# Complex-state attention on pairs of frames, with quadrant sums and table work placed by step

## The chip, the cores and the metric

The kernel runs on the eight cores of one Trainium2 chip, one element of the batch on each core. The metric is the time on the device of the slowest core, in microseconds. Engines are named as the profile names them: PE is TensorE, DVE is VectorE, ACT is ScalarE, POOL is GpSimd, SP is SyncE, which only issues DMAs here.

## What is computed

The model is an audio tower of four layers; the change touches the first attention alone. Its core in the reference:

```python
q, k, v = ((x @ w.T + b).reshape(batch, length, H, DQKV) for w, b in ...)   # H = 8 heads, DQKV = 32
kv = jnp.einsum('blhi,blhj->blhij', k, v)
mag = jnp.abs(phazor)
ph = (phazor / mag * jnp.exp(-mag)).astype(jnp.complex64)
prog = jnp.power(ph[None], t)
filt = prog * phazor_init[None]
conv = ifft(fft(filt, 2 * length) * fft(kv, 2 * length))[:, :length]
conv_with_past = conv + last[:, None] * prog[None] * ph[None, None]
out_h = jnp.einsum('blhi,blhij->blhj', q, conv_with_past.real)
out = out_h.reshape(batch, length, H * DQKV) @ wout_w.T + wout_b
```

So each head has 32 x 32 complex states, and each state is a linear recurrence over the 367 frames with a factor of its own: a decay `r` times a turn `unit`. A frame's output is the real part of the states, weighted with q and summed over i.

## The kernel before

Lanes lie on the 128 partitions: a tile holds four columns j of v by 32 rows i of k, so that a head has `TILES` = 8 tiles. The frames are cut into `SPANS` = 8 spans of `SPAN` = 46. A step n is one span c of one head h, n = 8 h + c, so there are 64 steps (`steps`), and two heads are a pair that shares one table.

The turn is taken out of the recurrence, so that what is scanned decays by the real `r` alone. In one step:

- GpSimd's `drive` (L704) multiplies u = k v with the drive table of 46 entries into `state`, real and imaginary part (128 x 736). `state` holds all spans of two heads.
- VectorE scans the real part and the imaginary part, 8 x (2 + 46) = 384 elements each, into PSUM (L807). `turn` (L778) multiplies with the turn table, real part only: the products of both parts. The carry (L813) turns the last state of the span into the first two terms of the next span. `make_u` (L771) makes one u of a later head, `LEAD` = 12 tiles ahead. `with_q` (L787) multiplies the sum of the previous step by q.
- TensorE's `add_parts` (L520) adds the two products of `turn` with the identity as weights, into `Z_BANK`; `fill_v` (L511) spreads v over the lanes from three bf16 parts, which TensorE and ScalarE split off by turns (L494, L501, L504, L608). `sum_rows` (L535) sums over i with `row_pick`, four column groups of the array side by side.
- ScalarE reads k and q (L613, L619), lays the decays (L626), and makes the products of the large table levels tile by tile (L130) and of the drive table (L145).
- GpSimd also builds the tables of the next pair: `TurnTables` doubles the entries 1, 2, 4, ... to 46. The products of levels 16 and 32 come from ScalarE; the sums (L123, L124, L151) are its own. The table of the first head is built in the stage ahead (`tokenize`), that of the second head on VectorE at the start of this stage.

Every engine has its own queue, written out by hand step by step, and executes it in order; semaphores tie the queues. Names end in what they count: `scanned`, `turned`, `z_ready`, `q_done`, `drive_done`.

## Time and profile before

| what | value |
|---|---|
| time, two runs | 700.91 and 731.34 us, median 716.12 us |
| profiled execution, time | 706.94 us |
| its span on the slowest core | 705.1 us |
| spans of the eight cores | 695.0 to 705.1 us |
| PE, DVE busy | 534.9 us (76%), 529.7 us (75%) |
| ACT, POOL busy | 306.9 us (44%), 238.4 us (34%) |
| the changed stage, scans | from 42.8 to about 274.5 us |

Busy shares are of the whole span, over stages that have different limits. What the change is worth has to be read from its stage. Durations in the timeline are of single instructions, which overlap on an engine at their ends; the pitch from start to start is what a queue of them costs.

### The profile page before, as it was taken

Reading aid. Unit: us, or ns where it says so; the run is one execution under the profiler, and the core shown is the slowest. Engines: PE = TensorE matmul, PEld = TensorE weight load, DVE = VectorE, ACT = ScalarE, POOL = GpSimd, SP = SyncE. Lnnn points to the kernel's source line nnn. Section 1 sums busy time; section 2 is a strip of 40 time slices with the busy share of each in tenths; the row PEclk is TensorE's granted clock in tenths of the full one; section 3 lists DMA queues with packets and bytes.
Section 4 is the critical chain, followed back from the end, with each engine's and each line's share of the span. In section 5 each row is a group of like instructions: output and inputs, shape, how many; then the busy total and the mean of one; then the engine's idle time right before and its main releaser. Section 6 shows DMA issues by size and latency. Waiting matters only on the chain. (4 is left out here: it accounts for less than half of the span.)

```text
span 705.1 us, 7479 instructions; the slowest of 8 cores (695.0 to 705.1 us)
## 1 busy us (share of the span) xinstructions
PE 534.9 (76%) x2298; PEld 293.4 (42%) x2298; DVE 529.7 (75%) x977; ACT 306.9 (44%) x678; POOL 238.4 (34%) x261
## 2 busy tenths in 40 slices
PE   5866667776666776898288889999799366668997
PEld 3423222332222333555043446777544211126776
DVE  6679999999999997654999995478352799933311
ACT  4356444544430000605455661443124498865442
POOL 6896693593753600200456660122200000000000
PEclk9869999799996869986578888899778755558999
DMA  5300000000000000740000000000330000000000
GB/s 124 123 0 0 0 0 1 0 1 1 0 1 0 0 0 1 229 153 0 1 1 0 0 1 1 1 1 1 108 133 1 0 1 0 1 0 1 1 1 11
DMA packets 8122, 15.90 MB, mean 23 GB/s; under 512 B 3889, under 2 KB 6674, under 8 KB 7314
## 3 DMA queue, kind: packets, MB, share of 16 engines
q1 hardware_dynamic: 8082, 15.42, 7.0%
q8 instruction: 18, 0.29, 0.2%
q14 instruction: 22, 0.18, 0.1%
HBM read 15.23 MB, written 0.19 MB: 22 GB/s over the span
## 5 line engine op out<-in xcount | busy, mean ns | idle before, releaser
L520 PE MATMUL ps<-phz_state,ident 128*128 128x368 f32 x256 | 111.6, 565 | 21.5 <-DVE phz_z L787 20.4
L704 POOL TENSOR_TENSOR phz_state<-phz_u,phz_drive 128x736 f32<-128x736 f32 x64 | 101.3, 1612 | 44.8 <-DVE phz_u L771 41.7
L807 DVE TENSOR_TENSOR_SCAN ps<-ps,phz_state 128x384 f32<-128x384 f32 x128 | 115.4, 948 | 0.1
L520 PEld LDWEIGHTS ps<-phz_state,ident 128*128 128x128 f32 x256 | 50.2, 217 | 61.5 <-issue 32.1
L1795 PE MATMUL ps<-wave_wav,wave_pick 128*32 128x367 f32 x256 | 42.8, 818 | 33.9 <-ACT wave_wav L1818 33.9
L1144 POOL TENSOR_TENSOR ssm_h<-ssm_u,ssm_b_lane 128x734 f32<-128x734 f32 x32 | 51.7, 1618 | 31.9 <-ACT ssm_b_lane L1124 25.7
L511 PE MATMUL ps<-phz_v_parts,phz_to_lanes 96*128 96x367 bf16 x64 | 22.1, 359 | 53.0 <-DVE phz_u L771 53.0
L778 DVE TENSOR_TENSOR phz_state<-ps,phz_turn 128x736 f32<-128x736 f32 x64 | 59.2, 925 | 2.2
L1218 DVE TENSOR_TENSOR_SCAN ssm_h<-ps,ssm_h 128x734 f32<-128x734 f32 x32 | 54.0, 1688 | 1.6 <-POOL ssm_h L1144 1.1
L1077 PE MATMUL ps<-ssm_hc,ident 128*128 128x367 f32 x128 | 55.1, 564 | 0.0
L1304 PEld LDWEIGHTS ps<-moe_w,moe_hid 128*128 128x128 f32 x384 | 45.7, 194 | 3.9 <-issue 0.8
L1304 PE MATMUL ps<-moe_w,moe_hid 128*128 128x128 f32 x384 | 45.9, 277 | 0.3 <-DVE moe_acc L1456 0.3
L1294 PE MATMUL ps<-normed,moe_w 128*128 128x367 f32 x128 | 43.9, 488 | 0.5 <-DVE normed L402 0.5
L1907 POOL MEMSET win_mask<- 128x256 f32 x1 | 0.3, 312 | 125.3 <-issue 125.3
L130 ACT ACTIVATE phz_prod<-phz_turn 128x32 f32<-128x32 f32 (+1 forms) x192 | 41.5, 308 | 2.0 <-POOL phz_turn L124 1.9
L1347 ACT ACTIVATE moe_hid<-ps,moe_b 128x367 f32<-128x367 f32 x64 | 33.6, 563 | 19.9 <-PE ps L1294 19.1
L511 PEld LDWEIGHTS ps<-phz_v_parts,phz_to_lanes 96*128 96x128 bf16 x64 | 6.2, 101 | 84.5 <-DVE phz_u L771 73.3
L771 DVE SCALAR_TENSOR_TENSOR phz_u<-ps,phz_vb,phz_k_rep 128x367 f32<-128x367 f32 x64 | 37.3, 592 | 4.3 <-PE ps L511 4.3
L1795 PEld LDWEIGHTS ps<-wave_wav,wave_pick 128*32 128x32 f32 x256 | 9.6, 158 | 66.0 <-ACT wave_wav L1818 42.5
L1812 ACT ACTIVATE wave_wav<-wave_idx,wave_minus_pi 128x2208 f32<-128x2208 int32 x16 | 34.2, 2135 | 6.1 <-DVE wave_idx L1872 6.1
L787 DVE TENSOR_TENSOR phz_z<-ps,phz_q_rep 128x368 f32<-128x368 f32 x64 | 34.1, 533 | 2.7 <-PE ps L520 2.7
L608 ACT CAST phz_v_parts<-ps 32x367 bf16<-32x367 f32 x24 | 10.9, 455 | 54.6 <-PE ps L504 47.1
(427 smaller groups left out, 994.7 us busy)
## 6 DMA issues: line engine op xcount, KB each, us to landing
moe_w<-in_moe_w SPq DMA_DIRECT2D x4, 2048.0 KB
...
```

The lines of the kernel that those rows point to most:

```text
L130: ins = self.nc.scalar.activation(self.products(c, m)[:, :, tile, :], self.turn[:, :, tile, 0:m], ACT.Copy, scale=self.turn[:, c, tile, n ...
L520: ins = nc.tensor.matmul(g.ps[:, Z_BANK, 0:TILES * SPAN].rearrange("p (a c) -> p a c", c=SPAN), g.ident[:, :], state[h % 2][:, part, c, :, ...
L704: ins = nc.gpsimd.tensor_tensor(state[h % 2][:, :, c, :, TERMS:], u[h % 2][:, :, c * SPAN:(c + 1) * SPAN].unsqueeze(1).broadcast_to(shape) ...
L771: stt(u[h % 2][:, t, 0:FRAMES], g.ps[:, v_bank(n), 0:FRAMES], g.vbias[:, n:n + 1], k_rep[h % 2][:, :], ALU.add, ALU.mult).then_inc(u_done, 1)
L778: tt(state[h % 2][:, :, c, :, TERMS:], scanned_state()[:, :, :, TERMS:], g.turn_tab[pair % TABLES][:, :, side * TILES:(side + 1) * TILES, ...
L807: nc.vector.tensor_tensor_scan(g.ps[:, STATE_BANK + part, 0:SCANNED], decays(h), mine, 0.0, ALU.mult, ALU.add).then_inc(scanned, 1)
L1077: ins = nc.tensor.matmul(g.ps[:, Y_BANKS[k], 0:FRAMES], g.ident[:, :], hc[st % RING][:, k, :], start=(st == 0), stop=(st == states - 1))
L1144: nc.gpsimd.tensor_tensor(h[st % 4][:, :, :], u[:, :, :], b_lane[st % RING][:, :].unsqueeze(1).broadcast_to([DIM, parts, FRAMES]), ALU.mul ...
L1218: nc.vector.tensor_tensor_scan(flat, d_a[st % sides], flat, 0.0, ALU.mult, ALU.add).then_inc(scanned, 1)
L1294: nc.tensor.matmul(g.ps[:, k, 0:FRAMES], w.w1[:, e, k * DIM:(k + 1) * DIM], x[:, 0:FRAMES], start=True, stop=True).then_inc(up_ready, 1)
L1304: ins = nc.tensor.matmul(out, hid[e % 2][:, k, c * DIM:(c + 1) * DIM], w.w2[:, e, k, :], start=(k == 0), stop=(k == inner - 1))
L1795: ins = nc.tensor.matmul(g.ps[group * rows:(group + 1) * rows, SUM_BANK, 0:FRAMES], g.wave_pick[:, part, n * rows:(n + 1) * rows], wav[b % ...
```

## The change

- Two frames are one block. GpSimd's `drive` multiplies u as before, into one of two buffers `driven`; new `add_blocks` on TensorE adds the two frames of a block into a bank, eight products of 64 x 64 (4 quadrants of the array x 2 frames, 184 columns each, f32). `add_parts` likewise becomes eight products of 64 x 64. A quadrant takes lanes 0 to 63 or 64 to 127 and puts them on the same half (x = 0, direct) or on the other one (x = 1, crossed).
- The two frames of a block are summed, and the state is scanned by blocks: two scans of 2 x 4 x (2 + 23) = 200 elements. `turn` reads each block's state twice, for both frames, with 736 elements as before. The carry is two instructions and stands after `make_u`, directly ahead of the next scan.
- What a block does not hold (a frame's own term, and that of the frame before in odd frames) is added apart: `near_keys` on GpSimd, four small products per group of four heads (`sum_same`, `sum_last`), `multiply_v` and `multiply_last_v` on VectorE, and four products into the projection's bank at the end.
- The turn table is doubled on its even entries only (23 of them, levels 1 to 16, all on GpSimd); the odd entries come from the even ones by one product (ScalarE, `odd_products_by_tile`) and one sum (GpSimd, `make_odd`). The drive table has products of 23 entries per tile (ScalarE, `drive_tiles`) and sums per head (`make_drives`); two DMAs per head move the crossed halves (`cross`).
- v is spread over the lanes by an f32 product with repeated weights (`v_lanes`), which ScalarE lays for each head (`lay_v`); the splitting into three parts is gone. `LEAD` is 10.
- The table pieces of GpSimd and ScalarE are placed by step in their loops.

```diff
+    def odd_products_by_tile(self, tiles):
         for tile in tiles:
             for c in range(2):
+                at = self.mine.start + tile
+                ins = self.nc.scalar.activation(self.in_block(self.prod[c], 0)[:, :, tile, :], self.even[:, :, tile, :], ACT.Copy,
+                                                scale=self.g.next[:, c, at:at + 1])
         return ins
+    def odd_sums(self):
+        return self.combine(self.odd[:, 0], self.odd[:, 1], *(self.in_block(self.prod[c], 0) for c in range(2)))
...
+    def drive_sums(self):
+        a, b = (self.prod[c].rearrange("p k (s x t) c -> p k s x t c", x=2, t=TILES // 2) for c in range(2))
+        return self.combine(self.drive[:, :, 0], self.drive[:, :, 1], a, b)
+LEVELS = (1, 2, 4, 8, 16)
...
+            done, tables = Steps(pool, table_step), TurnTables(nc, g, 0)
+            tables.begin(done)
+            for n in LEVELS:
+                done(tables.level(n, done))
+            tables.carries()
+            first = TurnTables(nc, g, 0, slice(0, 1))
             pool.wait_ge(decays_ready, 1)
-            tables.carries()
+            done(first.odd_products())
+            done(first.odd_sums())
+            done(first.drive_products())
...
+            def cross(h):
+                pair, side = divmod(h, 2)
+                sp.wait_ge(drives_ready, h + 1)
+                drive = g.drive_tab[pair % TABLES]
+                sp.dma_start(drive[0:HALF, side, :, CROSSED], drive[HALF:DIM, side, :, UNCROSSED]).then_inc(crossed[h % 2], 16)
+                sp.dma_start(drive[HALF:DIM, side, :, CROSSED], drive[0:HALF, side, :, UNCROSSED]).then_inc(crossed[h % 2], 16)
+            cross(0)
+            cross(1)
             dma_loads(sp, g, later_loads)
+            for h in range(2, HEADS):
+                cross(h)
...
+                nc.tensor.matmul(g.ps[:, v_bank(n), 0:FRAMES], g.v_lanes[h % 2][:, t, :], g.normed[:, 0:FRAMES],
+                                 start=True, stop=True).then_inc(v_filled, 1)
+            def add_blocks(n):
+                pe.wait_ge(drive_done, n + 1)
+                wait_from(pe, scanned, n)
+                for p in range(STRIDE):
+                    for x in range(2):
+                        for side in range(2):
+                            rows = slice(side * HALF, (side + 1) * HALF)
+                            to = 1 - side if x else side
+                            ins = nc.tensor.matmul(rows_of_blocks()[to * HALF:(to + 1) * HALF, x, :, :, TERMS:], g.ident[rows, rows],
+                                                   driven[n % 2][rows, :, x * HALF_TILES:(x + 1) * HALF_TILES, p:SPAN:STRIDE], start=(p == 0),
+                                                   stop=(p == STRIDE - 1))
+                ins.then_inc(paired, 1)
 
             def add_parts(n):
-                h, c = divmod(n, SPANS)
                 pe.wait_ge(turned, n + 1)
                 wait_from(pe, q_done, n)
                 for part in range(2):
-                    ins = nc.tensor.matmul(g.ps[:, Z_BANK, 0:TILES * SPAN].rearrange("p (a c) -> p a c", c=SPAN),
-                                           g.ident[:, :], state[h % 2][:, part, c, :, TERMS:],
-                                           start=(part == 0), stop=(part == 1))
+                    for x in range(2):
+                        out = g.ps[:, CROSSED_BANK if x else Z_BANK, 0:HALF_TILES * SPAN]
+                        for side in range(2):
+                            rows = slice(side * HALF, (side + 1) * HALF)
+                            to = 1 - side if x else side
+                            ins = nc.tensor.matmul(out[to * HALF:(to + 1) * HALF, :].rearrange("p (a c) -> p a c", c=SPAN),
+                                                   g.ident[rows, rows], back[n % 2][rows, x, part, :, :], start=(part == 0),
+                                                   stop=(part == 1))
                 ins.then_inc(z_ready, 1)
...
+            add_blocks(0)
             for n in range(steps):
                 h, c = divmod(n, SPANS)
+                if n + 1 < steps:
+                    add_blocks(n + 1)
+                add_parts(n)
                 if n + LEAD + 1 < LANE_TILES:
                     fill_v(n + LEAD + 1)
...
                 if c == 1 and h + 2 < HEADS:
                     fill_k(h + 2)
...
+                if c == 3 and h + 1 < HEADS:
                     fill_q(h + 1)
+                if c == 5 and h % HEAD_GROUP == 0:
+                    fill_v_rep(h // HEAD_GROUP)
+                if h % HEAD_GROUP == HEAD_GROUP - 1:
+                    if c == 5:
+                        sum_same(h // HEAD_GROUP)
+                    if c == 7:
+                        sum_last(h // HEAD_GROUP)
...
+            pe.wait_ge(last_out, 2)
+            for group in range(2):
+                nc.tensor.matmul(g.ps[:, KQ_BANK, 0:FRAMES], g.wout_rows[:, group, :], near_same[:, group, :],
+                                 start=(group == 0), stop=False)
+                nc.tensor.matmul(g.ps[:, KQ_BANK, 1:FRAMES:STRIDE], g.wout_rows[:, group, :], near_last[:, group, :],
+                                 start=False, stop=False)
             pe.wait_ge(out_copied, 2)
...
+            def odd_tiles(pair, tiles):
+                act.wait_ge(levels_ready, pair)
+                TurnTables(nc, g, pair).odd_products_by_tile(tiles).then_inc(odd_made, 1)
+            def drive_tiles(pair, side, tiles):
+                act.wait_ge(odd_ready, pair + 1)
+                TurnTables(nc, g, pair).drive_products_by_tile([side * TILES + t for t in tiles]).then_inc(drives_made, 1)
+            second = TurnTables(nc, g, 0, slice(1, 2))
+            read_k(0)
             act.wait_ge(pads_set, 1)
             spread_decay(0)
...
             read_k(1)
...
+            second.odd_products_by_tile(range(HALF_TILES))
             read_q(0)
...
+            second.odd_products_by_tile(range(HALF_TILES, TILES)).then_inc(odd_made, 1)
             spread_decay(1)
...
+            for n in range(steps):
+                h, c = divmod(n, SPANS)
+                pair, at = divmod(n, 2 * SPANS)
+                if c == 0 and h + 2 < HEADS:
+                    lay_v(h + 2)
+                if c == 1 and 1 <= h < HEADS - 1:
+                    spread_decay(h + 1)
+                if c == 1 and h + 2 < HEADS:
                     read_k(h + 2)
...
+                if c == 3 and h + 1 < HEADS:
                     read_q(h + 1)
...
+                if c == 5 and h % HEAD_GROUP == 0:
+                    read_v_rep(h // HEAD_GROUP)
+                if c == 6 and h == HEAD_GROUP:
                     copy_out(0)
...
+                if n < 4:
+                    drive_tiles(0, 1, range(2 * n, 2 * n + 2))
+                if pair + 1 < HEADS // 2:
+                    if 4 <= at < 7:
+                        odd_tiles(pair + 1, range((at - 4) * 5, PAIR if at == 6 else (at - 3) * 5))
+                    if at >= 8:
+                        side, i = divmod(at - 8, 4)
+                        drive_tiles(pair + 1, side, range(2 * i, 2 * i + 2))
...
+                    pool.wait_ge(crossed[h % 2], 32 * (h // 2 + 1))
+                wait_from(pool, paired, n - 1)
                 shape = [DIM, 2, TILES, SPAN]
+                nc.gpsimd.tensor_tensor(
+                    driven[n % 2][:, :, :, :], u[h % 2][:, :, c * SPAN:(c + 1) * SPAN].unsqueeze(1).broadcast_to(shape),
+                    g.drive_tab[pair % TABLES][:, side, :, DIRECT:CROSSED + 1, :, :].rearrange("p k x a c -> p k (x a) c"),
+                    ALU.mult).then_inc(drive_done, 1)
...
+            def start_levels(pair, last):
+                tables = TurnTables(nc, g, pair)
+                wait_from(pool, turned, 2 * (pair - TABLES + 1) * SPANS)
+                tables.begin(done)
+                for n in LEVELS[:last]:
+                    done(tables.level(n, done))
+            def make_odd(pair):
+                pool.wait_ge(odd_made, 1 + 3 * pair)
+                return TurnTables(nc, g, pair, slice(0 if pair else 1, 2)).odd_sums().then_inc(odd_ready, 1)
+            def make_drives(pair, side):
+                if pair or side:
+                    pool.wait_ge(drives_made, 4 * (2 * pair + side))
+                TurnTables(nc, g, pair, slice(side, side + 1)).drive_sums().then_inc(drives_ready, 1)
+            place = Steps(pool, near_step)
+            make_drives(0, 0)
+            start_levels(1, 3)
+            for n in range(steps):
+                h, c = divmod(n, SPANS)
+                pair, at = divmod(n, 2 * SPANS)
+                drive(h, c)
+                builds, follows = pair + 1 < HEADS // 2, pair + 2 < HEADS // 2
+                coming = TurnTables(nc, g, pair + 1)
+                if n == 0:
+                    make_odd(0)
+                if n == 1:
+                    near_keys(0)
+                if n == 4:
+                    make_drives(0, 1)
+                if n == 9:
+                    near_factors()
+                if n == 10:
+                    near_weights(0, g.init[:, 0, :])
+                if n == 11:
+                    near_weights(1, near_re[:, :])
+                if builds:
+                    if at == 0:
+                        done(coming.level_products(8))
+                    if at == 1:
+                        done(coming.level_sums(8))
+                    if at == 3:
+                        done(coming.level_products(16))
+                        coming.level_sums(16).then_inc(levels_ready, 1)
+                    if at == 7:
+                        make_odd(pair + 1)
+                    if at == 8:
+                        done(coming.carries())
+                    if at == 12:
+                        make_drives(pair + 1, 0)
+                if pair and at == 2:
+                    make_drives(pair, 1)
+                if follows:
+                    if at == 11:
+                        start_levels(pair + 2, 1)
+                    if at in (13, 15):
+                        rise = 2 if at == 13 else 4
+                        done(TurnTables(nc, g, pair + 2).level(rise, done))
+                if c == 6 and h + 1 < HEADS:
+                    near_keys(h + 1)
...
+            def scan(n):
+                for x in range(2):
+                    ins = nc.vector.tensor_tensor_scan(
+                        g.ps[:, STATE_BANK, x * SCANNED:(x + 1) * SCANNED],
+                        decays[n // SPANS % 2][:, x, :, :, :].rearrange("p k a c -> p (k a c)"),
+                        g.ps[:, BLOCK_BANK + x, 0:SCANNED], 0.0, ALU.mult, ALU.add)
+                ins.then_inc(scanned, 1)
             def turn(n):
                 h, c = divmod(n, SPANS)
                 pair, side = divmod(h, 2)
-                dve.wait_ge(scanned, 2 * (n + 1))
-                tt(state[h % 2][:, :, c, :, TERMS:], scanned_state()[:, :, :, TERMS:], g.turn_tab[pair % TABLES][:, :, side * TILES:(side + 1) * TILES, :], ALU.mult).then_inc(turned, 1)
+                dve.wait_ge(scanned, n + 1)
+                wait_from(dve, z_ready, n - 1)
+                shape = [DIM, 2, 2, HALF_TILES, BLOCKS, STRIDE]
+                blocks = rows_of_state()[:, :, :, :, TERMS - 1:ROW - 1].unsqueeze(5).broadcast_to(shape)
+                turns = g.turn_tab[pair % TABLES][:, :, side * TILES:(side + 1) * TILES, :].rearrange(
+                    "p k (x a) (m q) -> p x k a m q", x=2, q=STRIDE)
+                tt(back[n % 2][:, :, :, :, :].rearrange("p x k a (m q) -> p x k a m q", q=STRIDE), blocks, turns, ALU.mult
+                   ).then_inc(turned, 1)
+            def carry(n):
+                h, c = divmod(n, SPANS)
+                pair, side = divmod(h, 2)
+                dve.wait_ge(paired, n + 2)
+                ends = rows_of_state()[:, :, :, :, ROW - 1].rearrange("p x i a -> p x a i")
+                for o in range(2):
+                    ins = tt(rows_of_blocks()[:, :, o, :, 0:TERMS], ends,
+                             g.carry[pair % TABLES][:, o, :, side * TILES:(side + 1) * TILES].rearrange("p i (x a) -> p x a i", x=2),
+                             ALU.mult)
+                ins.then_inc(carry_step, 1)
+            def first_of(h):
+                dve.wait_ge(paired, h * SPANS + 1)
+                for x in range(2):
+                    tiles = slice(h * TILES + x * HALF_TILES, h * TILES + (x + 1) * HALF_TILES)
+                    ins = nc.vector.tensor_copy(rows_of_blocks()[:, x, :, :, 0:TERMS], g.first_terms[:, :, tiles, :])
+                ins.then_inc(carry_step, 1)
 
...
+            first_of(0)
             for n in range(steps):
                 h, c = divmod(n, SPANS)
-                pair, side = divmod(h, 2)
-                dve.wait_ge(drive_done, n + 1)
                 if c == 0:
                     dve.wait_ge(decay_ready, h + 1)
-                else:
-                    dve.wait_ge(carry_step, carries)
+                dve.wait_ge(carry_step, n + 1)
                 wait_from(dve, turned, n)
-                for part in range(2):
-                    mine = state[h % 2][:, part, c, :, :].rearrange("p a c -> p (a c)")
-                    nc.vector.tensor_tensor_scan(g.ps[:, STATE_BANK + part, 0:SCANNED], decays(h), mine, 0.0, ALU.mult, ALU.add
-                                                 ).then_inc(scanned, 1)
+                scan(n)
                 turn(n)
...
+                if n:
+                    with_q(n - 1)
                 if n + LEAD < LANE_TILES:
                     make_u(n + LEAD)
-                if n:
-                    with_q(n - 1)
+                if c + 1 < SPANS:
+                    carry(n)
+                elif h + 1 < HEADS:
+                    first_of(h + 1)
+                if h % HEAD_GROUP == HEAD_GROUP - 1 and c == 6:
+                    multiply_v(h // HEAD_GROUP)
+                if n == HEAD_GROUP * SPANS:
+                    multiply_last_v(0)
+            multiply_last_v(1)
```

Left out of it: the copies on VectorE that fill the first two value tables (`lay_values`) in `tokenize` ahead of the norm, behind a wait for 14 loads, three of them in runs of 16 bytes; `drive_products_by_tile`, which has two ScalarE instructions of 2 x 23 elements per tile and factor now; the new waits of `fill_k` and `fill_q` on the shared bank, the near products, the preparation of `unit2`, `next`, `starts` and `first_terms` in `tokenize` (11 small VectorE instructions), and 14 small loads there (11 of them for `near_loaded`).

## Rows read from the trace of the kernel before

**Rows 1.** Cores view: each core's span and mean granted clock

```profile
core 2: 695.0 us, clock 0.864
...
core 6: 705.1 us, clock 0.826
```

**Rows 2.** Windows: PE, PEld, DVE, ACT, POOL busy us (instructions), granted clock, DMA

```profile
70.00:100.00 30.00, 19.73 (x69) 8.45 (x68) 29.72 (x48) 15.22 (x59) 23.77 (x33) 1.00 0.00 0
...
130.00:160.00 30.00, 23.63 (x68) 10.15 (x68) 29.73 (x48) 15.21 (x59) 21.08 (x32) 0.83 0.00 1
```

**Rows 3.** Timeline of one step with a u: start us, duration us, instruction

```profile
149.79 0.53 DVE L787 TENSOR_TENSOR phz_z<-ps,phz_q_rep 128x368 f32<-128x368 f32 x1
...
150.24 1.80 DVE L807 TENSOR_TENSOR_SCAN ps<-ps,phz_state 128x384 f32<-128x384 f32 x2
...
150.47 1.48 PE L520 MATMUL ps<-phz_state,ident 128*128 128x368 f32 x4 [0.21 <-DVE phz_z L787]
...
151.87 0.82 PE L535 MATMUL ps<-phz_z,phz_row_pick 128*32 128x367 f32 x8
152.07 0.92 DVE L778 TENSOR_TENSOR phz_state<-ps,phz_turn 128x736 f32<-128x736 f32 x1
...
152.92 0.18 DVE L813 TENSOR_TENSOR phz_state<-ps,phz_carry 128x32 f32<-128x32 f32 x1
153.01 0.59 DVE L771 SCALAR_TENSOR_TENSOR phz_u<-ps,phz_vb,phz_k_rep 128x367 f32<-128x367 f32 x1
153.52 0.53 DVE L787 TENSOR_TENSOR phz_z<-ps,phz_q_rep 128x368 f32<-128x368 f32 x1
```

**Rows 4.** Timeline: first scans, and the scans of the last steps

```profile
42.77 1.81 DVE L807 TENSOR_TENSOR_SCAN ps<-ps,phz_state 128x384 f32<-128x384 f32 x2
...
269.46 1.80 DVE L807 TENSOR_TENSOR_SCAN ps<-ps,phz_state 128x384 f32<-128x384 f32 x2
...
272.69 1.80 DVE L807 TENSOR_TENSOR_SCAN ps<-ps,phz_state 128x384 f32<-128x384 f32 x2
```

**Rows 5.** Groups by line and shape: busy us, mean ns, idle before

```profile
L807 DVE TENSOR_TENSOR_SCAN ps<-ps,phz_state 128x384 f32<-128x384 f32 x128 | 115.4, 948 | 0.1
...
L704 POOL TENSOR_TENSOR phz_state<-phz_u,phz_drive 128x736 f32<-128x736 f32 x64 | 101.3, 1612 | 44.8 <-DVE phz_u L771 41.7 <-issue 3.0
...
L145 ACT ACTIVATE phz_prod<-phz_turn,phz_init 128x92 f32<-128x92 f32 x96 | 25.8, 357 | 0.1
...
L130 ACT ACTIVATE phz_prod<-phz_turn 128x32 f32<-128x32 f32 x96 | 20.9, 309 | 2.0 <-POOL phz_turn L124 1.9
...
L619 ACT ACTIVATE phz_q_rep<-ps,phz_qb 128x367 f32<-128x367 f32 x8 | 4.5, 560 | 24.2 <-PE ps L488 24.2
L115 POOL TENSOR_TENSOR phz_prod<-phz_turn 128x256 f32<-128x256 f32 x6 | 3.8, 646 | 0.2
...
L151 POOL TENSOR_TENSOR phz_drive<-phz_prod 128x368 f32<-128x368 f32 x1 | 1.0, 960 | 0.0
...
L1218 DVE TENSOR_TENSOR_SCAN ssm_h<-ps,ssm_h 128x734 f32<-128x734 f32 x32 | 54.0, 1688 | 1.6 <-POOL ssm_h L1144 1.1
```

**Rows 6.** Timeline: tiled products, column groups (L535) and row strips (L1584)

```profile
277.45 0.32 PEld L535 LDWEIGHTS ps<-phz_z,phz_row_pick 128*32 128x32 f32 x16 [0.52 <-issue]
277.45 0.52 PE L535 MATMUL ps<-phz_z,phz_row_pick 128*32 128x92 f32 x16
...
535.33 1.02 PE L1584 MATMUL ps<-att_q,att_k 32*128 32x384 f32 x8 [0.65 <-DVE att_q L1704]
```

**Rows 7.** Timeline: first u's, and the last projection of the stage

```profile
31.85 2.12 DVE L771 SCALAR_TENSOR_TENSOR phz_u<-ps,phz_vb,phz_k_rep 128x367 f32<-128x367 f32 x4
...
279.26 1.50 PE L596 MATMUL ps<-phz_head_out,phz_wout 128*128 128x367 f32 x4 [0.58 <-ACT phz_head_out L631]
```

**Rows 8.** Timeline: one batch of column-group products in a later stage

```profile
567.38 2.67 PE L1795 MATMUL ps<-wave_wav,wave_pick 128*32 128x367 f32 x16 [1.00 <-ACT wave_wav L1818]
```

**Rows 9.** DMA issues: KB of each and us from issue to landing

```profile
phz_init<-in_phazor_init SPq DMA_DIRECT2D x1, 64.0 KB, 3.1
```

458 lines of the change are left out of this document (208 added, 250 removed).

## The prediction

> **What bounds the kernel now.** I read the cores first: the slowest and the fastest lie 1.5% apart, so one core's trace stands for the run [rows 1]. The profiled execution took 706.94 us, 1.8 us more than its span. It stands 1.3% below the median of the two runs shown, 716.12 us, and near the faster, 700.91 us. I forecast against 706.9 us; about 2% of it (14 us) is what a measurement of this kernel can tell from no change.
>
> The windows over the changed stage come next: VectorE is busy 29.7 of 30 us while TensorE and GpSimd have room [rows 2]. So VectorE's queue sets the pace. The timeline gives its pitch, start to start: both scans 1.83 us, turn 0.85, carry 0.09, next u 0.51, product with q 0.45, together 3.73 us [rows 3]. The last steps have no u left and take 3.23 us [rows 4]. From the first scan at 42.77 us to the last step's at 272.69 us are 63 steps in 229.9 us: 52 of 3.73 and 11 of 3.23 make 229.5, so nothing stalls [rows 4].
>
> **VectorE's step.** Each of the two scans goes from 384 to 200 elements. Scans of 384 and 734 elements take 948 and 1688 ns [rows 5], 2.11 ns an element over 0.14 us, so 200 take 0.56 us. The second starts 0.04 us more than its elements after the first, as now (1.80 - 0.95 = 0.85 us for 384 [rows 3]), 0.46 us; the pair takes 1.02, with the semaphore 1.05 us. Turn (736 elements as before), u and q keep 0.85, 0.51 and 0.45. The carry becomes two instructions, and moves directly ahead of the scan that needs it: 0.09 + 0.17 + 0.03 = 0.29 us. The step is 3.15 us with a u, 2.64 without. Since the lead shrinks from 12 to 10, 54 steps have a u: 54 x 3.15 + 9 x 2.64 = 193.9 us; three products for the near frames (0.5, 0.35, 0.5, like q's) make 195.3. **Against 229.9 that is -34.6 us.**
>
> **TensorE.** Now two f32 products over 368 columns per step, four records in 1.48 us [rows 3]; 0.31 us each plus 0.2 us until the end. After, 16 products of 64 by 64 over 184 columns, 0.31 us each if alone (two records of half of 0.31), eight in `add_blocks`, eight in `add_parts`; and each `fill_v` is f32, 0.61 us, not bf16. The trace has no 64 by 64 product. The nearest rows are four column groups at once into one bank (16 records of 92 columns in 0.52 us; one after the other they would need 16 x 0.077 = 1.2) and row strips into different banks (eight records of 384 columns in 1.02 us, not 2.6) [rows 6]. I take four at once, as both rows have it: 0.61 + 0.2 = 0.8 us for each group of eight. Upper bound: one after the other, 2.5 us a group. The weight loads, 16 of 32 columns in 0.32 us [rows 6], make at most 0.7 us of 64 columns and lie beside the products. TensorE then needs some 2.6 us of 3.15, and `add_blocks(n+1)`, released by scan n, is there at 1.05 + 0.8 = 1.85 us of the step, where the carry that waits for it comes at 2.86 us. Cover: turn, q and u, 1.0 us to spare.
>
> The page TensorEngine Tiling (Array Packing) of the Trainium skill says under Restrictions and Gotchas that different row tiles cannot access one PSUM bank at the same time. The two halves of `side` are different row strips and write one bank, on other partitions; by that rule the sum would be near rival B's 736 us, by the rows 706.
>
> **Start and tail.** The second table on VectorE (its first u comes at 31.85 us [rows 7]) and the three-way splitting of v go. TensorE's queue to u number 8 then holds eight `fill_v`, two `fill_k` and `fill_q`, 11 x 0.61; with table work in the stage ahead ending about 1 us later (GpSimd's products of 368 elements, at most 0.97 us each, for one level less), u 8 is done at about 33.1, `drive(0)` at 34.7, `add_blocks(0)` at 35.5, the first scan at 36.0 us instead of 42.8: **-6.8**. VectorE fills two value tables there and so waits for three new loads in runs of 16 bytes, for which I have no row; from a load's 3.1 us to landing [rows 9] I allow 0 to +5 and take 0. The DMAs that cross the halves of head 0's table start at about 27.5 us; with 0.5 us each to issue and 3.1 to land [rows 9] they are there at 31.6, under the u's that last until 33.1. If that cover went, they would cost their own 4 us. At the end the last scan pair is 0.8 us shorter; the near products (four on the projection bank, 1100 columns, 1.8 us, where TensorE idles 0.6 for the copy now [rows 7]) and `multiply_last_v(1)` with its wait ahead of the last q (0.6) add 2.0: **+1.2**.
>
> **The pieces placed by step: new waits.** GpSimd needs 1.58 us a step for `drive` (1612 ns [rows 5]). Per pair of heads the pieces and `near_keys` come on top: 10 products and sums of 368 elements (0.97 us), and some 30 shorter ones of 0.25 to 0.65 us (256 elements) [rows 5], together about 19 us: 44.5 of 50.4 us. That fits on average. But `driven` has two buffers, so GpSimd is at most two steps ahead: `drive(n+1)` must end by 1.05 us of step n, plus the 1.0 us to spare. A piece that waits lets the next drive wait.
>
> At c = 3 ScalarE waits in `read_q(h+1)` for `fill_q`, which TensorE issues in step k behind `add_blocks(k+1)`, `add_parts(k)` (held by q of step k-1 until 2.45 us) and `fill_v`: 2.45 + 0.61 + 0.16 + 0.61 + 0.61 + 0.2 = 4.65 us. Behind `read_q` (0.56 us [rows 5]) stand the last drive tiles, 8 x 0.23 us (46 elements each, between 0.22 us for 32, 20.9 us over 96, and 0.27 for 92, 25.8 us over 96 [rows 5]), until 7.1. GpSimd's `make_drives`, placed after `drive(k+1)` and so ahead of `drive(k+2)`, waits for those: two sums 1.9, drive 1.6, `add_blocks(k+2)` 0.8, carry 0.3: step k+2 begins at 11.8 us, where 6.3 is due. **5.5 us, four times** (steps 3, 11, 27, 43): +22.0. Queued behind the waiting GpSimd instruction: every later drive; behind `add_blocks(k+2)` on TensorE: `add_parts(k+1)`, `fill_v`.
>
> In steps 5 and 37 `read_v_rep` has the same delay (5.2 us of that step), and behind it stand 22 odd tiles (4.8 us), for which `make_odd` (1.9) waits ahead of `drive(8)`: 10.0 + 1.9 + 1.6 + 0.8 + 0.3 = 14.6 where 9.45 is due: **5.2 twice, +10.4**; pair 1, without `read_v_rep`, about 1. The first steps, with `make_odd`, level 8 and `near_keys` between drives 0 and 2, run at GpSimd's pace: +2.
>
> **Clock.** TensorE idles through each long wait. Its rows at 1.2 GHz take twice as long (16 records in 2.67 us, in a stage where it stops for 1 us between batches [rows 8]), and the present loop has dips already [rows 2]. Per long wait between 0 (clock stays) and 2.4 us (`add_blocks` 0.6 more, then two steps in which TensorE's 4.1 us exceed 3.15); I take 0.6, the one product group that surely falls behind the idle time: +3.6.
>
> **Sum:** -34.6 - 6.8 + 1.2 + 22.0 + 10.4 + 1 + 2 + 3.6 = -1.2, so 705.7, say **706 us**. The saving is real on VectorE and is handed back as waits. With the bounds (clock 0 to 14, loads -1 to +4, 1 us either way on each of six waits) 692 to 721.
>
> **Rivals.** *A: the tables keep up.* ScalarE's tiles arrive before GpSimd asks for them and only the first steps' 2 us remain: 706.9 - 34.6 - 6.8 + 1.2 + 2 = 669, up to 675 with small waits. For it: both engines have room on average [rows 2]. Against: the order within one step, worked out above. Half-size waits, 675 to 692, lie between.
>
> *B (slower): quadrants two at a time.* The place is TensorE's queue between two scans. A group of eight takes 1.22 + 0.2 us. `add_blocks(n+1)` still ends in time (2.5 us), but `add_parts(n)` then runs to 3.7, `fill_v` to 4.5, `sum_rows` in two steps of eight to 5.2, while the next scan is done at 4.2: TensorE becomes the bound at about 3.6 us a step with u. It decides from the point where TensorE's step passes 3.15 us, a group of eight over about 1.1 us. 54 x 0.45 + 9 x 0.2 = 26, with 0.6 on each of six waits: 706 + 30 = 736, 728 to 738. For it: no row shows both kinds of tiling together, and the shared bank. With no overlap (2.5 us a group) the step is 5.9 us and the time about 850.
>
> *C (slower): the clock.* Each of six waits costs the full 2.4 us and more: 721 to 727.
>
> **How the numbers follow.** Forecast 0.45; A 0.15; half-size waits 0.12; B 0.18; C 0.05; no overlap 0.05. Faster by over 2% (below 693): 0.27; within: 0.45; slower: 0.28. The range leaves out A and the case without overlap, 0.20 together: 676 to 738. The likeliest case's own range is 692 to 721.
>
> **What would show it.** Scans of about 0.56 us and a step near 3.15 us in steps 54 and before where no table piece waits; VectorE idle ahead of the carry, with TensorE's `add_blocks` as releaser, in steps 4, 12, 28, 44 (5 us each) and 7, 39; GpSimd idle there for ScalarE. Eight quadrant products in 0.8 us. I would be wrong if TensorE has no idle time in the loop (B), if VectorE stays 99% busy (A), or if the granted clock stays at 0.5 through whole pairs (C).

## The result, and the profile after

The changed kernel takes 725.3 us (median of 11 runs, 718.8 to 730.1) against 705.6 us of the kernel before in the same session (median of 10). The ratio is 1.0281, 95% interval 1.0236 to 1.0327: it is slower by 2.8%, where 706 us was forecast. The time lies inside the whole range given, 676 to 738, but above the 692 to 721 of the case forecast. In some executions the cores of one die run at a lower granted clock and take longer; medians are over all runs, ratios leave those executions out. The profiled execution took 718.81 us; its slowest core ends at 717.0 us.

The cores first, with the clock, as in [rows 1]:

```profile
core 5: 717.0 us, clock 0.857
core 6: 708.7 us, clock 0.865
```

Then the windows over the changed stage of core 5, with the columns of [rows 2]. VectorE was busy 29.7 of 30 us before; now it is busy 20.6, 23.3 and 26.6:

```profile
70.00:100.00 30.00, 19.15 (x218) 10.12 (x217) 20.60 (x45) 16.38 (x66) 14.78 (x22) 0.89 0.09 32
100.00:130.00 30.00, 24.61 (x292) 13.14 (x292) 23.32 (x54) 8.93 (x35) 27.23 (x32) 0.89 0.06 14
130.00:160.00 30.00, 24.20 (x294) 12.79 (x292) 26.58 (x59) 17.05 (x69) 15.17 (x19) 0.94 0.01 2
```

No engine has become the bound. GpSimd comes nearest, with 27.2 of 30 us in the second window; in the run both_first below it is busy 29.0 us in a window in which VectorE is busy 29.3, so that load alone doesn't hold VectorE up. All engines wait in turn, and the waits view (engine, line waited for, total us, times, longest) names the ring: VectorE for TensorE's `add_blocks` (L548), TensorE for GpSimd's drive (L769), GpSimd for ScalarE's tiles (L176), ScalarE for TensorE's `fill_q` (L528).

```profile
PEld ps L548 <- POOL phz_driven L769: 61.0, 26, 7.9
...
ACT phz_q_rep L688 <- PE ps L528: 35.6, 7, 15.9
POOL phz_drive L112 <- ACT phz_prod L176: 35.6, 4, 9.9
DVE ps L908 <- PE ps L548: 35.2, 15, 6.3
```

Where nothing waits, VectorE's step is what the forecast says. The timeline from step 15, to be held against [rows 3], shows scans starting 3.16 us apart (3.73 before), and eight quadrant products, 16 records, in 0.89 us:

```profile
116.05 1.04 DVE L884 TENSOR_TENSOR_SCAN ps<-phz_decays,ps 128x200 f32<-128x200 f32 x2
...
117.13 0.92 DVE L899 TENSOR_TENSOR phz_back<-ps,phz_turn 128x736 f32<-128x736 f32 x1
...
117.24 0.89 PE L548 MATMUL ps<-phz_driven,ident 64*64 64x184 f32 x16
...
117.97 0.53 DVE L929 TENSOR_TENSOR phz_z<-ps,phz_q_rep 128x368 f32<-128x368 f32 x1
...
118.42 0.59 DVE L879 SCALAR_TENSOR_TENSOR phz_u<-ps,phz_vb,phz_k_rep 128x367 f32<-128x367 f32 x1
...
118.92 0.25 DVE L908 TENSOR_TENSOR ps<-ps,phz_carry 128x16 f32<-128x16 f32 x2
119.21 0.58 DVE L884 TENSOR_TENSOR_SCAN ps<-phz_decays,ps 128x200 f32<-128x200 f32 x1
```

And this is the first long wait, steps 3 and 4. Read it downwards as a chain: `fill_q` ends at 57.5; `read_q`; eight drive tiles queued behind it; two sums on GpSimd that waited 8 us for them; the drive; `add_blocks`; the carry, 6.32 us late.

```profile
55.81 1.04 DVE L884 TENSOR_TENSOR_SCAN ps<-phz_decays,ps 128x200 f32<-128x200 f32 x2
...
56.76 0.78 PE L528 MATMUL ps<-normed,phz_wq 128*128 128x367 f32 x2
...
57.57 0.57 ACT L688 ACTIVATE phz_q_rep<-ps,phz_qb 128x367 f32<-128x367 f32 x1 [1.86 <-PE ps L528]
...
58.04 1.92 ACT L176 ACTIVATE phz_prod<-phz_turn,phz_starts 128x46 f32<-128x46 f32 x8
...
60.03 0.96 POOL L112 TENSOR_TENSOR phz_drive<-phz_prod 128x368 f32<-128x368 f32 x1 [7.99 <-ACT phz_prod L176]
60.95 0.96 POOL L113 TENSOR_TENSOR phz_drive<-phz_prod 128x368 f32<-128x368 f32 x1
61.87 3.16 POOL L769 TENSOR_TENSOR phz_driven<-phz_u,phz_drive 128x736 f32<-128x736 f32 x2
...
63.52 1.50 PE L548 MATMUL ps<-phz_driven,ident 64*64 64x184 f32 x16 [5.98 <-POOL phz_driven L769]
...
65.08 0.26 DVE L908 TENSOR_TENSOR ps<-ps,phz_carry 128x16 f32<-128x16 f32 x2 [6.32 <-PE ps L548]
65.38 1.04 DVE L884 TENSOR_TENSOR_SCAN ps<-phz_decays,ps 128x200 f32<-128x200 f32 x2
```

The same 16 records take 1.50 us here and 0.89 us in the stretch before. The windows around them show the granted clock (third number from the end) at the lower of its two levels, 1.2 GHz, after 6 us in which TensorE had nothing to do, and for some 4 us more:

```profile
56.00:60.00 4.00, 1.54 (x8) 0.68 (x4) 2.73 (x5) 2.43 (x10) 0.00 (x0) 1.00 0.02 4
60.00:63.50 3.50, 0.00 (x0) 0.00 (x0) 0.00 (x0) 2.22 (x10) 3.47 (x4) 0.60 0.07 18
63.50:65.10 1.60, 1.58 (x20) 1.26 (x24) 0.01 (x1) 0.00 (x0) 1.60 (x2) 0.50 0.33 79
65.10:67.50 2.40, 2.40 (x18) 0.99 (x10) 2.33 (x6) 0.00 (x0) 2.40 (x3) 0.50 0.58 198
```

Answering to [rows 4]: the first scan starts at 40.63 (42.77 before), the last step's at 289.02 (272.69), the stage's last add on VectorE ends at 299.4 (281.4 before). By the median of the eight cores that add starts at 297.1 us, 280.3 before: +16.8. The stages behind it take 417.6 us on core 5 (423.7 on the core profiled before, which ran them at the lower clock of [rows 1]). So the loss lies within the changed stage.

### The profile page after: what moved, and what is told of

It is laid out like the page before. It is cut to its first block and busy times, and to the rows that moved or that the text cites. A ratio compares the mean times of both kernels' runs of the same rounds, so it can differ in the third digit from the quotient of the medians.

```text
span 717.0 us, 11482 instructions; the slowest of 8 cores (708.7 to 717.0 us)
## 1 busy us (share of the span) xinstructions
PE 544.4 (76%) x4134; PEld 321.2 (45%) x4134; DVE 492.1 (69%) x1035; ACT 315.9 (44%) x730; POOL 258.6 (36%) x288
## 5 line engine op out<-in xcount | busy, mean ns | idle before, releaser
L769 POOL TENSOR_TENSOR phz_driven<-phz_u,phz_drive 128x736 f32<-128x736 f32 x64 | 103.2, 1616 | 27.8 <-PE ps L548 25.1
L548 PE MATMUL ps<-phz_driven,ident 64*64 64x184 f32 x1024 | 62.4, 361 | 49.2 <-POOL phz_driven L769 45.9
L548 PEld LDWEIGHTS ps<-phz_driven,ident 64*64 64x64 f32 x1024 | 36.5, 143 | 89.1 <-POOL phz_driven L769 61.0
L563 PE MATMUL ps<-phz_back,ident 64*64 64x184 f32 x1024 | 59.5, 351 | 14.8 <-DVE phz_z L929 14.2
L884 DVE TENSOR_TENSOR_SCAN ps<-phz_decays,ps 128x200 f32<-128x200 f32 x128 | 66.5, 565 | 2.5
L536 PE MATMUL ps<-normed,phz_v_lanes 128*128 128x367 f32 x128 | 61.6, 572 | 0.8 <-DVE phz_u L879 0.7
L899 DVE TENSOR_TENSOR phz_back<-ps,phz_turn 128x736 f32<-128x736 f32 x64 | 59.2, 925 | 2.2
L176 ACT ACTIVATE phz_prod<-phz_turn,phz_starts 128x46 f32<-128x46 f32 x224 | 52.2, 328 | 5.6 <-POOL phz_turn L113 5.6
L563 PEld LDWEIGHTS ps<-phz_back,ident 64*64 64x64 f32 x1024 | 39.3, 145 | 31.7 <-DVE phz_back L899 22.5
L1943 PEld LDWEIGHTS ps<-wave_wav,wave_pick 128*32 128x32 f32 x256 | 9.6, 158 | 65.7 <-ACT wave_wav L1966 42.5
L908 DVE TENSOR_TENSOR ps<-ps,phz_carry 128x16 f32<-128x16 f32 x112 | 14.4, 174 | 35.2 <-PE ps L548 35.2
```

The costliest lines, as they stand in the source:

```text
L176: ins = self.nc.scalar.activation(self.in_block(self.prod[c], p)[:, :, tile, :], self.in_block(self.turn, p)[:, :, tile, :], ACT.Copy, sca ...
L536: nc.tensor.matmul(g.ps[:, v_bank(n), 0:FRAMES], g.v_lanes[h % 2][:, t, :], g.normed[:, 0:FRAMES], start=True, stop=True).then_inc(v_fille ...
L548: ins = nc.tensor.matmul(rows_of_blocks()[to * HALF:(to + 1) * HALF, x, :, :, TERMS:], g.ident[rows, rows], driven[n % 2][rows, :, x * HAL ...
L563: ins = nc.tensor.matmul(out[to * HALF:(to + 1) * HALF, :].rearrange("p (a c) -> p a c", c=SPAN), g.ident[rows, rows], back[n % 2][rows, x ...
L769: nc.gpsimd.tensor_tensor(driven[n % 2][:, :, :, :], u[h % 2][:, :, c * SPAN:(c + 1) * SPAN].unsqueeze(1).broadcast_to(shape), g.drive_tab ...
L884: ins = nc.vector.tensor_tensor_scan(g.ps[:, STATE_BANK, x * SCANNED:(x + 1) * SCANNED], decays[n // SPANS % 2][:, x, :, :, :].rearrange(" ...
```

## The experiments

All ratios are against runs of the kernel before on the same chip in the same session. The first four share one session (before: 701.3 us), the next four another (701.1 us), the last two a third (700.7 us); the changed kernel's 1.028 is from a session of its own. What was expected in us was counted from its 725.3 us, and nearly all came out lower; the last table, in the next section, says why.

**q_first: ScalarE's drive tiles ahead of its waits.**

```diff
                 if c == 1 and h + 2 < HEADS:
                     read_k(h + 2)
+                if n == 0:
+                    for i in range(4):
+                        drive_tiles(0, 1, range(2 * i, 2 * i + 2))
+                if at == 8 and pair + 1 < HEADS // 2:
+                    for i in range(4):
+                        drive_tiles(pair + 1, 0, range(2 * i, 2 * i + 2))
...
-                if n < 4:
-                    drive_tiles(0, 1, range(2 * n, 2 * n + 2))
...
-                    if at >= 8:
+                    if at >= 12:
```

> ScalarE makes the drive tiles of (0, 1) all in step 0, and those of side 0 all at the start of step 8 of a pair, ahead of lay_v, read_k and read_q; nothing else is changed. Theory (tiles stand behind read_q in ScalarE's queue, GpSimd waits for them, every drive stands behind that): the four idle times of VectorE of 6.3 us in steps 4, 12, 28, 44 go, and of the 5.5 us of small ones behind them most; 725.3 - 25 to - 31 = 694 to 700 us. The two of 6.6 and 7.0 us at make_odd stay. Rival 1 (GpSimd has too much work, the waits only move): at most 5 us less, 720 or more, with new idle time in other steps. Rival 2 (TensorE's quadrant products or its low clock are the bound): no change, 722 to 727.

Measured: 687.2 us, ratio 0.981 (0.974 to 0.987). The four waits of 6.3 us are gone, and two of three on the odd entries stand at their old size (7.0 and 6.7 us; pair 1's is 2.7):

```profile
73.44 0.26 DVE L922 COPY ps<-phz_first_terms 128x16 f32<-128x16 f32 x2 [6.67 <-PE ps L548]
...
127.75 0.26 DVE L922 COPY ps<-phz_first_terms 128x16 f32<-128x16 f32 x2 [2.66 <-PE ps L548]
...
185.90 0.26 DVE L922 COPY ps<-phz_first_terms 128x16 f32<-128x16 f32 x2 [7.02 <-PE ps L548]
```

The mechanism holds, and the time is below the 694 to 700 us expected: 4.7 points of ratio are 33 us, where the four waits' own length is 25.3. The followers of each (0.25 to 2.0 us in the next step, 5.5 together) went with them.

**both_first: the odd tiles too.** As above, and all 16 odd tiles of a pair at entry 3, ahead of `read_q`; GpSimd's `make_drives(0, 1)` one step earlier.

```diff
+                if at == 3 and pair + 1 < HEADS // 2:
+                    for i in range(3):
+                        odd_tiles(pair + 1, range(i * 5, PAIR if i == 2 else (i + 1) * 5))
                 if c == 3 and h + 1 < HEADS:
                     read_q(h + 1)
...
-                    if 4 <= at < 7:
-                        odd_tiles(pair + 1, range((at - 4) * 5, PAIR if at == 6 else (at - 3) * 5))
...
-                if n == 4:
+                if n == 3:
```

> As q_first, and ScalarE also makes all 16 odd tiles of the next pair ahead of read_q in step 3 of a pair, so that they no longer stand behind read_v_rep; GpSimd's make_drives(0, 1) goes from step 4 to step 3, since both use one product buffer. Theory: all six long waits and the one of 2.3 us go, of 51.2 us of waits some 5 to 8 us remain (the first steps at GpSimd's pace); 725.3 - 43 to - 46 = 679 to 682, up to 686. Rival 1 (GpSimd's load): the waits that go come back in the steps behind, 700 or more. Rival 2 (TensorE): 720 or more.

Measured: 670.7 us, ratio 0.953 (0.947 to 0.960); run again, 670.5 us, 0.9565 (0.954 to 0.959). That is below the 679 to 686 expected. VectorE's waits for `add_blocks` are 1.9 us ahead of the first scan and 2.7 us in the loop, VectorE is as busy as before the change, and the granted clock is full:

```profile
70.00:100.00 30.00, 26.60 (x344) 14.14 (x342) 29.29 (x66) 15.60 (x62) 28.99 (x39) 1.00 0.04 8
100.00:130.00 30.00, 26.97 (x345) 14.68 (x346) 29.29 (x69) 17.93 (x72) 25.54 (x30) 1.00 0.04 8
```

This kernel does all of the work of the changed one, in another order on ScalarE's queue (and one piece of GpSimd's a step earlier). It is 4.5% faster than the kernel before and 7% faster than the changed one.

**no_tables: the floor.** The order of both_first, and no table work for pairs 1 to 3: it leaves out their levels, odd entries, drive tables and crossing DMAs, and all heads use the tables of pair 0.

```diff
-                builds, follows = pair + 1 < HEADS // 2, pair + 2 < HEADS // 2
+                builds, follows = False, False
...
-                drive = g.drive_tab[pair % TABLES]
+                drive = g.drive_tab[0]
```

> Leaves work out: no tables are made for pairs 1 to 3 (levels, odd entries, drive tables, crossing DMAs); all heads use the tables of pair 0. Order as in both_first. It prices VectorE, TensorE and drive alone. Theory: the loop runs at 3.16 us a step with u and 2.65 without, 196 us and about 3 of first waits, so 725.3 - 49 = 674 to 679. Rival 2 (TensorE's quadrants or clock are a bound of their own): steps over 3.4 us, 690 or more.

Measured: 672.4 us, 0.949 (0.941 to 0.956), the same as both_first within the intervals, and a little below the 674 to 679 expected. Its 63 steps take 195.4 us (first scan 40.97, last step's 236.41); by the median of the eight cores they take 195.6, and 198.8 in both_first. So the table work of both_first is hidden but for some 3 us.

```profile
70.00:100.00 30.00, 26.81 (x345) 14.45 (x344) 29.29 (x67) 3.53 (x8) 16.38 (x12) 1.00 0.01 2
```

**four_buffers: more lead for GpSimd.** Four `driven` buffers instead of two, the order of the changed kernel.

```diff
-        driven = [s.sb(f"driven{p}", [DIM, 2, TILES, SPAN]) for p in range(2)]
+        driven = [s.sb(f"driven{p}", [DIM, 2, TILES, SPAN]) for p in range(4)]
...
-                wait_from(pool, paired, n - 1)
+                wait_from(pool, paired, n - 3)
```

> driven has four buffers instead of two, so that GpSimd may be two steps further ahead; all queues keep their order. Theory (GpSimd waits at a place in its queue for tiles whose time TensorE's step sets; the drive behind it is due at a fixed step): the long waits stay as they are, only the small ones may go, 720 to 726. Rival 3 (GpSimd's look-ahead is what is short): the waits shrink by up to two steps each, 700 or less.

Measured: 715.5 us, 1.019 (1.014 to 1.024), below the 720 to 726 expected. The seven waits behind ScalarE are still there, none shorter: 6.32, 6.93, 6.32, 2.68, 6.33, 7.05, 6.31 us. Two of them in the trace, with a follower:

```profile
106.89 0.26 DVE L908 TENSOR_TENSOR ps<-ps,phz_carry 128x16 f32<-128x16 f32 x2 [6.32 <-PE ps L548]
110.66 0.27 DVE L908 TENSOR_TENSOR ps<-ps,phz_carry 128x16 f32<-128x16 f32 x2 [0.51 <-PE ps L548]
...
211.24 0.25 DVE L918 COPY ps<-phz_first_terms 128x16 f32<-128x16 f32 x2 [7.05 <-PE ps L548]
```

Buffers do not help a queue that stands still in front of its own wait. Nor do they shorten the followers: the 0.51 us above stands at 0.50 on core 7 of the changed kernel, and five of the eight cores here show 1.67 to 1.96 us. Over the eight cores the loop's waits for `add_blocks` sum to 49.9 to 53.2 us, against 49.1 to 51.8 in the changed kernel. The ratio fell by 0.9 points, with intervals that just touch; the last table shows that cores of like clock gained 1 us.

**odd_pairs: one part alone.** Only the odd tiles of pairs 1 and 2 go ahead of `read_q`.

```diff
+                if pair and at == 3 and pair + 1 < HEADS // 2:
+                    for i in range(3):
+                        odd_tiles(pair + 1, range(i * 5, PAIR if i == 2 else (i + 1) * 5))
...
-                    if 4 <= at < 7:
+                    if pair == 0 and 4 <= at < 7:
```

> The changed kernel with one edit: in pairs 1 and 2 ScalarE makes the odd-entry tiles of the next pair's table at the start of entry 3, ahead of that entry's read_q and read_v_rep. Pair 0 and all drive tiles stay as in the changed kernel. Theory (each wait is a piece of ScalarE's table work that stands behind a read at the end of a step, and each piece carries its own wait): the waits at steps 23 and 39 with their followers go (2.3 + 0.2 + 7.0 + 0.9 = 10.4 us in the changed kernel's profile), the four of 6.3 us at steps 4, 12, 28 and 44 and the 6.6 us of step 7 stay within 0.4 us each. Time 10 us under the changed kernel: ratio to the kernel before 1.009 to 1.019. Rival (the waits have one budget: TensorE is short of its clock for the tables' sake and what is taken from one wait comes back at the others): the remaining waits grow and the ratio stays at 1.023 or above.

Measured: 703.8 us, 1.004 (1.002 to 1.006): more than expected, outside its range. In the trace the waits of steps 23 and 39 are gone and the five others stand at 6.31, 6.82, 6.32, 6.33, 6.32 us. The stage is 10.0 us shorter than in the changed kernel's trace, as the theory has it; where the rest of the 17 us by ratio comes from stands beside the last table. Each late piece carries its own wait. One of those that stayed:

```profile
83.07 0.26 DVE L921 COPY ps<-phz_first_terms 128x16 f32<-128x16 f32 x2 [6.82 <-PE ps L548]
```

**start_later, both_start: the seven small operations.** The start missed by 4.6 us, and seven VectorE operations (2.0 us) stand ahead of norm's scale chain.

```diff
+            dve.wait_ge(norm_ready, 1)
+            done(nc.vector.tensor_scalar(scale[:, :], scale[:, :], eps, 1.0, ALU.add, ALU.max))
+            done(nc.vector.reciprocal(scale[:, :], scale[:, :]))
...
+            tt(v[:, :], v[:, :], th[:, :], ALU.mult).then_inc(y_ready, 1)
+
             dve.wait_ge(root_ready, 2)
             dve.wait_ge(params_loaded, 48)
...
-            dve.wait_ge(norm_ready, 1)
-            done(nc.vector.tensor_scalar(scale[:, :], scale[:, :], eps, 1.0, ALU.add, ALU.max))
-            done(nc.vector.reciprocal(scale[:, :], scale[:, :]))
...
-            tt(v[:, :], v[:, :], th[:, :], ALU.mult).then_inc(y_ready, 1)
```

> The changed kernel with one edit: the seven small VectorE operations that make r2, the first terms and the starts stand behind the second level of the tanh product instead of ahead of norm's scale chain. Theory (these seven, 2.0 us with their waits in the profile, are what the start lost against the forecast): norm's reciprocal runs at 11.3 us instead of 13.2, the token norm is done 1.5 to 2 us earlier, the first scan begins at 38.6 to 39.2 us instead of 40.6, the time falls by 1.5 to 2 us: ratio to the kernel before 1.024 to 1.027. Rival (the start is bound elsewhere, by GpSimd's first tables, which wait for these operations through decays_ready, or by TensorE's run of projections at half clock): the first scan stays within 0.5 us of 40.6 us and the time doesn't move.

> The two edits together: ScalarE's drive tiles ahead of read_q and its odd tiles ahead of the reads of entry 3 (as in the run both_first, whose time against the kernel before was 0.953), and the seven small VectorE operations behind the tanh product. If the edits add: 1.5 to 2 us below both_first, ratio 0.948 to 0.953, first scan at 39.4 us instead of 41.4, loop waits as there (4.6 us). If the start is bound elsewhere: the same as both_first within 0.3%.

Measured: start_later 721.5 us, 1.029 (1.027 to 1.032), no change; both_start 675.4 us, 0.959 (0.956 to 0.962), against 0.9565 of both_first beside it: no gain, though 1.5 to 2 us were expected of each. The reciprocal did move from 13.2 to 10.7 us, but norm's first copy stayed (22.68 us before this edit, 22.99 after it), since the seven operations and the six copies of `lay_values` still stood ahead of it in the queue:

```profile
19.57 1.71 DVE L434 COPY phz_v_lanes<-phz_wv 128x256 f32<-128x256 f32 x2
...
21.53 1.40 DVE L434 COPY phz_v_lanes<-phz_wv 128x256 f32<-128x256 f32 x2
...
22.99 0.54 DVE L417 COPY normed<-ps 128x367 f32<-128x367 f32 x1
```

**start_gaps, both_gaps: the copies as well.** On top of the edit above, the copies go into norm's two pauses.

```diff
-            for h in range(2):
-                lay_values(nc.vector.tensor_copy, g, g.v_lanes[h], h)
...
-            norm.vector(dve)
+            norm.vector(dve, lambda h: lay_values(nc.vector.tensor_copy, g, g.v_lanes[h], h))
```

> The changed kernel with two edits of the start: the seven small VectorE operations behind the tanh product (as in start_later, where the centred copy of the token norm stayed at 23.0 us and the first scan at 40.6), and the six copies of lay_values (3.7 us) taken out from ahead of the token norm: head 0's behind the norm's first copy, head 1's behind its reciprocal, where VectorE waits 1.25 and 1.87 us for others. Theory (VectorE's own queue ahead of the norm sets the start: hidden is there at 18.1 us in start_later and its centred copy runs at 23.0): the norm's copy runs at 19.6 to 20.5 us, its last multiply ends 1.5 to 2.5 us earlier than 27.4, the first scan begins at 37.6 to 39.2 us, time 1.5 to 2.5 us less: ratio to the kernel before 1.022 to 1.027 where the changed kernel gave 1.028. Rival (TensorE's projections, which the first k and v products wait for, or their half clock set the start): the norm ends earlier and the first scan stays within 0.6 us of 40.6.

> ScalarE's tiles ahead of the reads (both_first, 0.9565 of the kernel before when last run) with the two edits of the start. If the edits add: first scan at 38 to 39.5 us instead of 41.9, waits of the loop as in both_first (4.6 us), time 2 to 3 us below both_first, ratio 0.948 to 0.956. If the start gives back what it takes (the first steps wait for GpSimd's and ScalarE's first tables instead): VectorE's waits for add_blocks in the first four steps grow by what the first scan gained and the last scan stays within 0.6 us of 240.9.

Measured: start_gaps 717.0 us, 1.0225 (1.019 to 1.026); both_gaps 669.5 us, 0.9565 (0.954 to 0.959), the very ratio of both_first. In start_gaps norm's copy runs at 20.25 and the first scan at 38.20 on the core in the trace. But over the eight cores of that execution the first scan begins anywhere from 38.2 to 42.5 us, with a median of 40.0 (40.2 in the changed kernel, 39.6 and 39.9 in the two runs of both_first, 39.7 in both_gaps). The edit moves the norm and leaves the first scan within a spread that has another source. Two cores of one execution of the changed kernel, core 4 and then core 5, in the window from 24 to 30 us:

```profile
24.00:30.00 6.00, 5.22 (x20) 3.64 (x20) 2.50 (x12) 2.19 (x7) 3.07 (x5) 0.91 0.01 3
...
24.00:30.00 6.00, 5.70 (x19) 4.54 (x20) 1.03 (x10) 1.03 (x4) 1.67 (x3) 0.50 0.01 3
```

Core 4 begins its first scan at 38.2 us, core 5 at 40.6. Of the 24 cores of the changed kernel, start_gaps and both_gaps, the six with a clock of 0.79 or more in that window begin between 38.0 and 39.6 us, the seventeen with 0.50 to 0.60 between 39.6 and 42.5 (one with 0.70 at 40.0). A load that comes 1.5 us later on a few cores adds to it. As a test of the order of VectorE's work the two runs are inconclusive: start_gaps stands 0.6 points below the changed kernel with intervals that overlap (by cores of like clock, as in the last table, 0.9 us), both_gaps shows nothing.

## Why the forecast failed, by its own steps

Changed stage on the profiled cores: forecast -1.2 us, measured +18.0.

| Term | forecast | measured | missed by |
|---|---|---|---|
| VectorE's 63 steps without waits | 195.3 | 248.4 - 51.2 = 197.2 | +1.9 |
| First scan | -6.8 | 40.63 - 42.77 = -2.1 | +4.7 |
| Tail | +1.2 | 10.4 - 8.7 = +1.7 | +0.5 |
| Four q-waits, with 0.6 each of the clock term | 24.4 | 4 x 6.3 = 25.3 | +0.9 |
| Two waits behind `read_v_rep`, with 0.6 each of it | 11.6 | 6.6 + 7.0 = 13.7 | +2.1 |
| Pair 1 (with its follower) and first steps | 3.0 | 2.5 + 2.7 = 5.2 | +2.2 |
| Rest of the clock term: steps that follow a long wait (6.8), and a wait of 0.2 near the end | 0 | 7.0 | +7.0 |

**The waits were placed right.** The long ones stand in the steps named (4, 12, 28, 44, and 7 and 39), with the chain named, and q_first, both_first and odd_pairs took each out by moving the tiles that cause it. VectorE's step is right to 0.01 us (3.16 and 2.65 against 3.15 and 2.64).

**The step that failed is the clock term: "I take 0.6, the one product group that surely falls behind the idle time".** The prediction had bounded each long wait's clock cost by 0 and 2.4 us (0.6 for `add_blocks`, then steps in which TensorE at half clock takes longer than VectorE) and counted the first part alone, +3.6 for six waits. Both parts came: 0.6 us within each wait, and a follower in the next step, 0.25, 0.39, 1.66, 1.61, 0.87 and 2.00 us, 6.8 together. The term measured is 10.4. After the wait of step 12 TensorE does all of its queue at half clock: `add_blocks`, `add_parts`, `fill_v`, `sum_rows`, and only then the `add_blocks` that the next carry needs:

```profile
102.84 1.51 PE L548 MATMUL ps<-phz_driven,ident 64*64 64x184 f32 x16 [5.98 <-POOL phz_driven L769]
...
104.02 1.63 POOL L769 TENSOR_TENSOR phz_driven<-phz_u,phz_drive 128x736 f32<-128x736 f32 x1
...
104.13 1.45 PE L563 MATMUL ps<-phz_back,ident 64*64 64x184 f32 x16
...
105.50 1.59 PE L536 MATMUL ps<-normed,phz_v_lanes 128*128 128x367 f32 x2
...
107.02 0.83 PE L604 MATMUL ps<-phz_z,phz_row_pick 128*32 128x367 f32 x2
...
108.40 0.91 PE L548 MATMUL ps<-phz_driven,ident 64*64 64x184 f32 x16
...
109.39 0.26 DVE L908 TENSOR_TENSOR ps<-ps,phz_carry 128x16 f32<-128x16 f32 x2 [1.66 <-PE ps L548]
```

```profile
101.80:108.40 6.60, 5.56 (x42) 2.46 (x42) 3.25 (x7) 5.98 (x24) 6.44 (x9) 0.50 0.14 31
108.40:115.00 6.60, 5.80 (x88) 3.37 (x84) 5.47 (x13) 0.59 (x2) 6.37 (x10) 0.99 0.00 0
```

GpSimd is not what that step waits for: the drive that this `add_blocks` reads ended at 105.65, the scan at 105.75, and TensorE comes to it at 108.40, when `sum_rows` is done. So it is with all 54 followers on the eight cores of this execution: the drive had ended 1.2 to 4.0 us before, and `add_blocks` began within 0.1 us of the end of TensorE's previous product. On core 7 the clock came back sooner, in the middle of `fill_v` (1.03 us, not 1.59), and the same follower is 0.50 us:

```profile
106.43 1.03 PE L536 MATMUL ps<-normed,phz_v_lanes 128*128 128x367 f32 x2
...
108.14 0.88 PE L548 MATMUL ps<-phz_driven,ident 64*64 64x184 f32 x16
...
109.09 0.26 DVE L908 TENSOR_TENSOR ps<-ps,phz_carry 128x16 f32<-128x16 f32 x2 [0.50 <-PE ps L548]
```

No run sets the clock by itself; that it makes the follower is read from these traces, and no experiment has it as its one edit. With the pair 1 wait, put at 1 and measured at 2.3, and the odd waits, 0.8 and 1.2 us longer than priced, the loop waited 51.2 us instead of 39.0.

**The second miss is the start, -6.8 against -2.1.** It has three parts. The token norm was done at 27.06, not 24.95 us (+2.1): I gave the new work of VectorE ahead of it 1 us for GpSimd's sake and nothing for VectorE's own seven operations (2.0 us) and its `lay_values` (3.7 us; the loads it waits for were there). From the norm to the eighth u took 9.75 us, not 8.15 (+1.6): TensorE ran at clock 0.50 from 24 to 30 us, and its first `fill_k` took 1.56 us instead of 0.78. From there to the first scan 3.8 us, not 2.9 (+0.9). The clock of that window goes with the first scan over 24 cores, as told above, but no run set it; and the experiments on the start did not settle what a better order of VectorE's work would return.

**The rivals.** B, quadrants two at a time, is refuted: eight products take 0.89 us at full clock, near the 0.8 priced for four at once, where two at a time were priced at 1.4 and one after the other at 8 x 0.31 = 2.5. The page TensorEngine Tiling (Array Packing) of the Trainium skill, under Restrictions and Gotchas, has it that different row tiles can't access one PSUM bank at once; this trace doesn't agree, for two row strips that write other partitions of the bank. A, the tables keep up, was forecast at 669 us; it did not happen in the changed kernel, and both_first at 670.5 shows that it needed only the other order. C, the clock, given 0.05, names the step that failed, and 725.3 lies in its 721 to 727. That agreement is partly luck: its full 2.4 us on six waits, in place of 0.6, make 716.5 by the prediction's own sum, and the rest came from the start and the other waits. The clock did not stay low through whole pairs, as its sign had it, but came back within 5 us of the end of each long wait.

**The range.** The bounds named for the likeliest case (clock 0 to 14 in place of 3.6, loads -1 to +4, 1 us either way on six waits) add up to 695 to 726, not to 692 to 721. So taken the case would have held the measured time, with the clock near its upper bound. The terms of the q-wait add up to 11.7, not 11.8; that changes nothing.

**Ratios against traces.** Undoing waits gave more by the ratio than by the traces: 33 us in q_first, 17 in odd_pairs, 6 in four_buffers. The spans of the single cores, with their mean clock, show why. In the changed kernel 52 of the 96 core spans on record (12 executions) have a mean clock of 0.85 or more, and their median is 711.5 us; the other 44 have 0.79 to 0.84, with a median of 722.0. In odd_pairs and four_buffers all of them (64 and 32) have 0.85 or more, in q_first and both_first 30 of 32, in no_tables 28 of 32. The kernel before stands at 696 us by such cores in each session. Between like cores the changes are what the waits say:

| Run | Expected, us | By ratio | Like cores | 63 steps, median of 8 cores |
|---|---|---|---|---|
| q_first | -25 to -31 | -33 | -30.1 | -32.3 |
| both_first | -39 to -46 | -52 | -47.6 | -49.1 |
| no_tables | -46 to -51 | -56 | -51.2 | -52.3 |
| four_buffers | -5 to +1 | -6 | -1.0 | -0.6 |
| odd_pairs | -10 | -17 | -11.3 | -10.7 |

So part of the changed kernel's 2.8% is how often its cores ran at the lower clock; like cores are 15 us, 2.2%, slower than before. One execution of start_later, whose loop is that of the changed kernel, shows both kinds of core: cores 0 to 3 (mean clock 0.86) take 246.7 to 248.5 us for the 63 steps, cores 4 to 7 (0.83) 251.1 to 253.8.

**What stays open.** Why so many cores of the changed kernel ran at the lower clock. The long waits alone don't bring it about: four_buffers has them all, and none of its 32 core spans is below 0.85.
